# One of an image's 72 patch gathers moved from GpSimd's indirect DMA to 128 single-row DMAs of SyncE

## The edit

The gather of group 17, column 3 leaves GpSimd. TensorE turns that column of the indices into one partition, VectorE adds the table's front offset and writes 128 integers, and SyncE reads them 16 at a time into registers and issues one 2 KB DMA for each of the 128 rows into a buffer of its own. The 128 rows are issued in four quarters of 32, between SyncE's other work. ScalarE waits for them ahead of group 17.

```diff
+ROWS_AT_ONCE, LOADED = 32, 16
+        patch_rows = sb("patch_rows", [P, 4 * P])
+        idx_row = sb("idx_row", [1, P], U32)
@@ SyncE
+            def gather_rows(i, par, quarter):
+                if quarter == 0:
+                    sp.wait_ge(indices_ready, i + 1)
...
+                    sp.wait_ge(table_written, TABLE_WRITES * (i + 1))
...
+                    need(sp, partial_sums, 3 * GROUP * NG * i)
...
+                for p0 in range(ROWS_AT_ONCE * quarter, ROWS_AT_ONCE * (quarter + 1), LOADED):
+                    _, rows = nc.values_load_multi_w_load_instructions(
+                        idx_row[0:1, p0:p0 + LOADED], engines=[mybir.EngineType.SP], min_val=0,
+                        max_val=FRONT + HP * WP, skip_runtime_bounds_check_because="positions are clipped")
+                    for p, row in enumerate(rows):
+                        sp.dma_start(patch_rows[p0 + p:p0 + p + 1, :],
+                                     tables[par][bass.ds(row, 1), :]).then_inc(rows_gathered[quarter], 16)
+
             def body(i, par, stages, load):
+                if "C" in stages:
+                    gather_rows(i, par, 0)
                 if "D" in stages:
                     store(i - 1, 1)
+                if "C" in stages:
+                    gather_rows(i, par, 1)
                 if "A" in stages and load:
                     need(sp, x1_made, 2 * (i + 1) + 2)
                     sp.dma_start(x_in[:, 1 - par, :], ...).then_inc(x_loaded[1 - par], 16)
                 if "C" in stages:
+                    gather_rows(i, par, 2)
                     store(i, 0)
+                    gather_rows(i, par, 3)
                 if "B" in stages:
                     sp.wait_ge(b_scalar, after(B_SCALAR, "xt2", i + 1))
                     ...                                    # the four writes of the next table
@@ GpSimd
                     for j in range(GROUP):
+                        if by_rows(g, j):
+                            continue
@@ ScalarE, first_product
-                act.wait_ge(gathered[g % RING], 16 * GROUP * (NG // RING * i + g // RING + 1))
+                act.wait_ge(gathered[g % RING], 16 * gathers_until(i, g))
+                if g == NG - 1:
+                    for arrived in rows_gathered:
+                        act.wait_ge(arrived, 16 * ROWS_AT_ONCE * (i + 1))
@@ VectorE, at group 17, step 7 of the image before
+            def row_indices(m):
+                dve.wait_ge(indices_turned, m + 1)
+                for arrived in rows_gathered:
+                    need(dve, arrived, 16 * ROWS_AT_ONCE * m)
+                nc.vector.tensor_scalar(idx_row[:], small[0:1, 0:P], float(FRONT), None,
+                                        ALU.add).then_inc(indices_ready, 1)
@@ TensorE, at group 16 of the image before
+            def turn_indices(m, rows_before):
+                pe.wait_ge(b_vector, after(B_VECTOR, "flat", m))
+                pe.wait_ge(row_copied, rows_before)
+                nc.tensor.transpose(small[0:1, 0:P], flat[:, NT - 1, TAPS - 1:TAPS], ident[:]).then_inc(indices_turned, 1)
```

More of the change, by code:

```diff
@@ L185, in program @@
         gathered = [sem(f"gathered{r}") for r in range(RING)]
+        rows_gathered = [sem(f"rows_gathered{k}") for k in range(P // ROWS_AT_ONCE)]
+        rows_admitted = sem("rows_admitted")
+        indices_turned, indices_ready = sem("indices_turned"), sem("indices_ready")
         first_products = sem("first_products")
@@ L197, in program @@
         FILLS = 5
+        TABLE_ENDS, TABLE_WRITES = 12, 64
         predT = small[:, 16:16 + 2 * P].rearrange("p (s q k) -> p s q k", s=2, q=4)
@@ L202, in by_chunk, with by_rows, patches_of, gathers_until @@
             return t.rearrange("p (q s) k -> p s q k", s=2)
+        def by_rows(g, j):
+            return (g, j) == (NG - 1, GROUP - 1)
+        def patches_of(g, j):
+            return patch_rows[:] if by_rows(g, j) else patch[:, g % RING, j, :]
+        def gathers_until(i, g):
+            return (2 * GROUP - 1) * i + GROUP * (g // RING + 1) - 1 if g % RING == RING - 1 and g > RING else \
+                (2 * GROUP - (g % RING == RING - 1)) * i + GROUP * (g // RING + 1)
         def schedule(engine, body, tail):
@@ L246, in store @@
                 sp.dma_start(dst, result[:, h, :]).then_inc(result_written[h], 16)
+            def gather_rows(i, par, quarter):
+                if quarter == 0:
+                    sp.wait_ge(indices_ready, i + 1)
+                    sp.sem_inc(rows_admitted, 1)
+                    sp.wait_ge(table_ends, 16 * TABLE_ENDS)
+                    sp.wait_ge(table_written, TABLE_WRITES * (i + 1))
+                    sp.sem_inc(rows_admitted, 1)
+                    need(sp, partial_sums, 3 * GROUP * NG * i)
+                    sp.sem_inc(rows_admitted, 1)
+                for p0 in range(ROWS_AT_ONCE * quarter, ROWS_AT_ONCE * (quarter + 1), LOADED):
[5 more added lines that the diff above has]
+                                     tables[par][bass.ds(row, 1), :]).then_inc(rows_gathered[quarter], 16)
             def body(i, par, stages, load):
+                if "C" in stages:
+                    gather_rows(i, par, 0)
                 if "D" in stages:
                     store(i - 1, 1)
+                if "C" in stages:
+                    gather_rows(i, par, 1)
                 if "A" in stages and load:
@@ L268, in tail @@
                 sp.wait_ge(stats_admitted, 2 * B)
+                sp.wait_ge(rows_admitted, 3 * B)
                 sp.wait_ge(groups_admitted, NG * B)
@@ L285, in body @@
                         pool.wait_ge(b_vector, after(B_VECTOR, "idx", i))
-                        pool.wait_ge(table_ends, 16 * 12)
-                        pool.wait_ge(table_written, 64 * (i + 1))
+                        pool.wait_ge(table_ends, 16 * TABLE_ENDS)
+                        pool.wait_ge(table_written, TABLE_WRITES * (i + 1))
                     need(pool, partial_sums, 3 * GROUP * (NG * i + g - RING + 1))
@@ L311, in first_product @@
                     col = (GROUP * (g // TAPS) + j) * TAPS + g % TAPS
-                    last = nc.scalar.activation(partial[:, g % 2, j, :], patch[:, g % RING, j, 0:P], ACT.Copy,
+                    last = nc.scalar.activation(partial[:, g % 2, j, :], patches_of(g, j)[:, 0:P], ACT.Copy,
                                                 scale=weight[:, par, 0, col:col + 1])
@@ L603, in slot @@
                 if "B" in stages:
+                    if (g, k) == (17, 7):
+                        row_indices(m)
                     if (g, k) == (4, 10):
@@ L647, in body @@
                                 out=summed[:, g % SUMS, j, :] if c == 3 else partial[:, g % 2, j, :],
-                                in0=patch[:, g % RING, j, c * P:(c + 1) * P],
+                                in0=patches_of(g, j)[:, c * P:(c + 1) * P],
                                 scalar=weight[:, par, c, col:col + 1], in1=partial[:, g % 2, j, :],
@@ L746, in sums @@
                         need(pe, row_copied, 2 * n)
+                        need(pe, indices_ready, n - 1)
                         group_sum(2, mv[:, 1, 0:1], norm_tensor)
@@ L791, in slot @@
                         last.then_inc(b_tensor, 1)
+                    if g == 16:
+                        turn_indices(m, 2 * m + (4 if "A" in stages else 2))
                 if "A" in stages:
@@ L798, in slot @@
                             need(pe, b_vector, after(B_VECTOR, "p0", n - 1))
+                            need(pe, indices_ready, n)
                         pixel_norms(n)
```

## The program it belongs to

```python
x = x + _L0_conv_ref(_gn(x), ...)   # sim = relu(xn^T xn)**2; t = W xf + b; out = t sim^T
x = x + _L1_conv_ref(_gn(x), ...)   # deformable 3x3 convolution

# in the second, for each of 1024 pixels and 9 taps, a position p = grid + offset(x) + ad(x) * step
idx = (qx.astype(jnp.int32) * Wp + qy.astype(jnp.int32)).reshape(b, -1)
x_off = g_lt * gather(q_lt_x, q_lt_y) + g_rb * gather(q_rb_x, q_rb_y) \
      + g_lb * gather(q_lt_x, q_rb_y) + g_rt * gather(q_rb_x, q_lt_y)
out = conv2d(x_off * mm, w_conv, None, ks, 0)      # 9 taps, 128 -> 128 channels
```

## The kernel as it stood

| what | value |
|---|---|
| median of 3 runs | 3016.1 us (3015.89 to 3018.85) |
| the profiled execution's own time | 3010.2 us |
| its span | 3008.4 us |
| GpSimd busy | 2191.1 us, 73%, 2304 gathers |
| TensorE matmul / weight load busy | 2517.4 us, 84% / 1249.9 us, 42% |
| VectorE busy | 2241.9 us, 75% |
| ScalarE busy | 1869.6 us, 62% |
| granted TensorE clock, mean | 0.919 |
| software DMA queue (gathers) | 604.13 MB, 65.9% of 16 DMA engines |
| hardware DMA queue (SyncE) | 118.67 MB, 13.0% |

### One profiled run, no edit

The page is one execution under the profiler, slowest core; times in us unless marked ns, Lnnn a source line. Parts: engine busy times, 40 slices in busy tenths (PEclk is TensorE's granted clock), DMA queues, the critical chain, the costliest instruction groups (busy, mean ns, idle before and its releaser), DMA issues. The chain is left out here.

```text
span 3008.4 us, 52425 instructions
## 1 busy us (share of the span) xinstructions
PE 2517.4 (84%) x10240; PEld 1249.9 (42%) x10240; DVE 2241.9 (75%) x8933; ACT 1869.6 (62%) x4482; POOL 2191.1 (73%) x2311
## 2 busy tenths in 40 slices
PE   7888888888888888888888888888888887888755
PEld 3444444443444444444443444444444443444322
DVE  2577777777778777777777777778777777777776
ACT  3666666666666666666566666666666666666533
POOL 0667777777777777777777777777777777777776
PEclk9999999898998999999999998999999999899865
DMA  1778887888887888877888878888878888878886
GB/s 32 219 232 256 256 247 232 256 253 253 256 242 236 256 251 255 256 234 243 259 250 255 258 232 245 259 252 254 260 230 249 259 250 254 256 221 245 251 251 185
DMA packets 366825, 725.05 MB, mean 241 GB/s; under 512 B 41933, under 2 KB 206694, under 8 KB 366566
## 3 DMA queue, kind: packets, MB, share of 16 engines
q0 software_dynamic: 184320, 604.13, 65.9%
q1 hardware_dynamic: 182246, 118.67, 13.0%
HBM read 621.83 MB, written 100.81 MB: 240 GB/s over the span
## 5 line engine op out<-in xcount | busy, mean ns | idle before, releaser
L293 POOL DMA_INDIRECT patch<-patches,idx x2304 | 2190.4, 951 | 803.1 <-issue 569.3
L646 DVE SCALAR_TENSOR_TENSOR partial<-patch,weight,partial 128x128 f32<-128x128 f32 x4608 | 1329.1, 347 | 639.9 <-ACT partial L312 637.8
L312 ACT ACTIVATE partial<-patch,weight 128x128 f32<-128x128 f32 x2304 | 714.2, 358 | 648.8 <-DMA patch<-patches,idx 532.7
L666 PE MATMUL turned<-ident,summed 128*128 128x128 f32 x2304 | 565.8, 325 | 334.2 <-DVE summed L646 317.2
L646 DVE SCALAR_TENSOR_TENSOR summed<-patch,weight,partial 128x128 f32<-128x128 f32 x2304 | 675.5, 338 | 0.1
L674 PE MATMUL conv<-sample,wconv 128*128 128x512 f32 x1152 | 660.8, 658 | 0.0
L666 PEld LDWEIGHTS turned<-ident,summed 128*128 128x128 f32 x2304 | 314.1, 145 | 810.8 <-DVE summed L646 556.9
L703 PE MATMUL gramian<-xg 128*128 128x512 f32 x1024 | 598.8, 669 | 4.0 <-ACT tT L348 2.6
L713 PE MATMUL acc<-sim,tT 128*128 128x512 f32 x1024 | 543.9, 614 | 1.9 <-DVE scaled L487 1.3
L320 ACT ACTIVATE sample<-turned 128x512 f32<-128x512 f32 x576 | 339.2, 589 | 295.4 <-PE turned L666 294.1
L325 ACT ACTIVATE relu<-gramian 128x512 f32<-128x512 f32 x512 | 303.9, 594 | 122.7 <-PE gramian L703 121.3
(11 more groups left out here) (80 smaller groups left out, 1420.8 us busy)
## 6 DMA issues: line engine op xcount, KB each, us to landing
patches<-xT SPq DMA_DIRECT2D x128, 640.0 KB, 9.8
patch<-patches,idx POOLq DMA_INDIRECT x2304, 3.7
x_in<-x_dram SPq DMA_DIRECT2D x32, 512.0 KB, 5.3
out_dram<-result SPq DMA_DIRECT2D x64, 256.0 KB, 3.8
wconv<-w_conv_dram SPq DMA_DIRECT2D x1, 576.0 KB, 4.1
wpred<-w_pred_dram SPq DMA_DIRECT2D x1, 135.0 KB, 2.8
grid<-grid_dram SPq DMA_DIRECT2D x1, 72.0 KB, 2.5
shift<-shift_dram SPq DMA_DIRECT2D x1, 72.0 KB, 3.2
```

Source lines behind the costliest of these rows:

```text
L293: nc.gpsimd.indirect_dma_start(patch[:, g % RING, j, :], None, tables[par], bass.IndirectOffsetOnAxis(ap=idx[:, par, col:col + 1], axis=0) ...
L312: last = nc.scalar.activation(partial[:, g % 2, j, :], patch[:, g % RING, j, 0:P], ACT.Copy, scale=weight[:, par, 0, col:col + 1])
L646: nc.vector.scalar_tensor_tensor(out=summed[:, g % SUMS, j, :] if c == 3 else partial[:, g % 2, j, :], in0=patch[:, g % RING, j, c * P:(c ...
L666: last = nc.tensor.transpose(turned[:, j * P:(j + 1) * P], summed[:, g % SUMS, j, :], ident[:])
```

## Forecast, written ahead of the run

It took GpSimd's gathers to set the pace before; then start to store 62.4, rows 16.6 and table 16 to 20 us made a cycle of about 95.3 us against 90.4, +152 us over 31 images: 3165 us, range 2978 to 3480.

## Timing with the edit

The kernel now needs 6.8% more time.

The kernel takes 3222.8 us (3217.6 to 3224.15, four runs) against 3016.0 us before: ratio 1.0681, 95% interval 1.0668 to 1.0695. That is 206.8 us more, 6.5 us for each of 32 images.

What follows compares the result with a forecast made beforehand.

Steps and rivals of the forecast that it cites:

- The last quarter of the rows would hold the table writes up, and GpSimd would wait for the table.: SyncE between first store and next table's writes: only 8.05 us to spare for the fourth quarter's 16.6 us of rows.
- A quarter of 32 rows takes about 16.6 us, 0.52 us a row.: SyncE's row issue: 0.52 us a row, middle estimate from plain issues of 0.33 and 0.71 us; all four quarters 66 us.
- the twelve plain transfers at the program's start: SyncE's plain issues in the profile before: twelve small ones took 3.92 us, 0.33 us each, a bound for a row.
- 0.33 us and 200 ns together: SyncE's rows, second estimate: plain issue plus the skill's register load, 0.53 us a row and 17 us a quarter.
- The table is ready for GpSimd 16 us after its first write, or up to 20.: Table write to GpSimd's next start: 16 to 20 us, 16 if the table meets fewer gathers.
- its 152 us: Whole kernel: predicted loss over 31 images from a cycle of about 95.3 us against 90.4.
- One gather fewer is worth at most 40 us, and with cheap rows GpSimd's 71 gathers set the pace at 2980 us.: GpSimd: at most 1.25 us an image, 40 us or 1.3%, to 2976 us; cheap rows give 2980 us.
- the small margin of the table: Table before GpSimd's first gather: writes issue 19.96 us ahead, gather only 0.17 us later than usual spacing, table hardly early.
- its own best case: Rival: row about 0.33 us, table in 16 us, cycle 89.2 us, 71 gathers set 2980 us; chance of faster 0.25.
- GpSimd sets the pace.: GpSimd before the change: 72 gathers take 90.1 us, image to image 90.38 us, while ScalarE waits for patches.

## Looking back

### Why the prediction was right in direction and too low in size

The main cause: SyncE issues 32 of the 128 row transfers between the store of an image's first half and the writes of the next image's table. The first write therefore goes out 17.34 us after the store instead of 8.30, 9.06 us after its data (`xT`, ScalarE's copy of the transposed input) is ready; the table lands late, and GpSimd stands idle 8.66 us before each image's first gather instead of 0.55. The cycle went from 90.66 to 97.47 us and the time from 3016.0 to 3222.8 us. With the same transfers, but the table writes issued ahead of those 32 rows, the kernel took 3070.1 us: the order alone is 153 of the 207 us. The other 54 us remain because the last 32 rows, now behind the writes, reach ScalarE late: it waited 253.0 us for them, 8.2 us an image, and finished the next `xT` 2.5 us later, 73.33 us after GpSimd's start instead of 70.81. With that order and two neighbouring rows in each DMA, so half the issues and register loads for as many bytes, no such wait was left and the kernel took 3009.8 us. Both parts are thus time in which SyncE issues rows: in the changed kernel ahead of the table writes, in the reordered one ahead of ScalarE's last group of the image.

Step by step:

- *The last quarter of the rows would hold the table writes up, and GpSimd would wait for the table.* This was right: with the table writes issued ahead of that quarter 153 of the 207 us were gone, and in the changed kernel the first gather came 0.89 to 0.91 us behind the table's landing in each of 23 images. With 16 more rows behind the store and as many fewer ahead of it, the time rose to 3317.7 us, in one run.
- *A quarter of 32 rows takes about 16.6 us, 0.52 us a row.* Near: from the end of the store to the first table write it was 1642.35 - 1625.23 = 17.12 us, 0.535 us a row. The pieces were not those of the estimate. The DMA instruction of a row has a median of 0.228 us in the trace, but from one row to the next it was (3.15 - 0.23) / 7 = 0.42 us over eight in succession, above the 0.33 us of the twelve plain transfers at the program's start; and from the end of the store to the first row, which is mostly the load of 16 registers, passed 2.27 us, 0.14 us a register. The Trainium skill (Runtime: NRT & Kernel Launch, Instruction fetch mechanics) puts a register load at about 200 ns; by this trace, where the registers are loaded from SBUF, it is at most 0.14 us. That 0.33 us and 200 ns together came to about the same 17 us is luck: the two differences cancelled.
- *The table is ready for GpSimd 16 us after its first write, or up to 20.* The lower end went into the sum; it was 17.53 us. This is the main mis-sized term: 1.5 us an image, 31 x 1.5 = 47 us. With 0.4 us on the rows, 0.2 us on the way to the store and 0.4 us for the store's own issue, the cycle came out at 97.47 us. The forecast gave 95.3 us, while its stated terms (start to store 62.4, rows 16.6, table 16) add up to 95.0; and its 152 us on 3016 would be 3168. The forecast of 3165 us, 149 over the kernel before, had 72% of the 207 us.
- *One gather fewer is worth at most 40 us, and with cheap rows GpSimd's 71 gathers set the pace at 2980 us.* The bound held, the pace did not; this step failed. With 71 gathers and one plain block of 128 neighbouring rows in place of the row transfers the kernel took 3001.3 us, ratio 0.9969 (0.9954 to 0.9984), against 3013.7 us for the kernel before beside it: 12 us of 40. GpSimd's row of gathers, 71 x 1.25 = 88.8 us, is not the only cycle: from its start through ScalarE's `xT` (70.78 us) and the table (19.45 us) to its next start it is 90.25 us, just above it. The prediction used the small margin of the table for its loss and not for its bound on the gain; the 89.2 us of its own best case lie above 88.8 as well. That case also wanted the table 16 us after its first write, which took 19.45 us here.
- *GpSimd sets the pace.* Only by a hair: before the change its first gather of an image waited 0.55 us in the mean in place of the usual 0.30 us, and in ten of 23 images it was the table that held it. After it, one gather more or less hardly counted: with the rows in place and the 72nd gather put back the kernel took 3238.3 us, some 15 us more and not 40.

### What to carry to other kernels

Work moved to an engine that looks idle is priced by what stands behind it in that engine's own order: SyncE stood waiting some 80 of 90 us, but the 8 us between two of its items were all that the cycle allowed. Before a saving on the engine that sets the pace is counted, the second cycle should be closed in numbers too (here GpSimd's start, `xT`, table, next start, 90.25 us against 88.8), since it caps the gain even when the move itself is free. When a transfer must be issued in many pieces, put the issue that others wait for ahead of it, and then look when the last piece reaches the engine that reads it.

### What the runs showed of the hardware

The table took the less time the fewer gathers ran beside it: 19.45 us from the first write to GpSimd's next start with 71 gathers and one plain block in place of the rows, where GpSimd's last gather comes 17.1 us after that write; 17.53 us in the changed kernel, where it comes 7.9 us after; 12.60 us with 16 more of the rows behind the store, where it comes 0.2 us after (one run). The four writes were the same. The stretch in which the changed kernel's table lands has a DMA share of 0.97 and then 1.04, and in the second part GpSimd issues one gather. A late write is thus partly paid back: 7.97 us later (25.31 against 17.34) cost 2.78 us of cycle. The Trainium skill says that DMAs started by the scalar, sync or gpsimd engine run on the same 16 DMA engines and interleave (DMA: Bandwidth & Descriptors, Issuing engines are not separate DMA queues); by these numbers the trace agrees.

A row transfer with its address from a register has a DMA instruction of 0.228 us, but SyncE takes 0.42 us from one to the next, and 0.535 us with its share of the register loads.
